# A two-layer graph network on one core: sixth weight tile in half loads, two bands of weights on the other queue

## Chip, cores and metric

One core of one Trainium2 chip. The metric is the device time of one execution in microseconds (us), the median of several runs. The times of the kernel before are 142.82, 142.35 and 141.67 us.

## The reference

A graph attention layer with sixteen heads over 96 nodes, a residual and a layernorm, then a second graph layer with scalar attention, again with residual and layernorm. Cut to what is computed:

```python
q = x @ wq.T + bq;  k = x @ wk.T + bk;  v = x @ wv.T + bv            # x: 96 x 1024, weights 1024 x 1024, f32
q2, k2, v2 = (q @ wiq.T + biq), (k @ wik.T + bik), (v @ wiv.T + biv)  # as 16 heads of 64
scores = einsum('hnd,hmd->hnm', q2, k2) / 8 + mask                    # mask from 3168 edges and their types
out = einsum('hnm,hmd->hnd', softmax(scores), v2) @ wo.T + bo
x = layernorm(x + out)
h = x @ W                                                             # W: 1024 x 1024
e = exp(-leaky_relu((h @ a_l)[src] + (h @ a_r)[dst], 0.1))
h_prime = segment_sum(e * h[dst], src) / (segment_sum(e, src) + 1e-5)
x = layernorm(x + elu(h_prime))
```

Eight matrices of 4 MB each are read, 34 MB in all with the small inputs.

## The kernel before

**Tiles.** The seven matrices of the first layer are streamed in the order wq, wk, wiq, wik, wv, wiv, wo, each as four tiles of 256 output rows, 1 MB each: tiles 0 to 27 (wq 0 to 3, wk 4 to 7, ..., wiv 20 to 23, wo 24 to 27). A tile lands in `raw`, which has six slots (`NRAW`), slot `tile % 6`. VectorE transposes it in 32 x 32 blocks into `wt`, six slots too, in two halves of 128 output rows (`transpose_tile`, line 651), and TensorE multiplies each half from there (line 924 for wq, wk, wiq, wik, wv; line 938 for wiv; line 1029 for wo, the output projection). The eighth matrix, W of the second layer, goes to `gat_w_sb` in four more units of 1 MB (28 to 31) that are put between the tiles: `UNITS` is the order of all 32 units.

**Loads and queues.** A tile is loaded in four bands of 32 partitions (256 KB each, `load_bands`, line 312). Bands 0 and 1 (`EVEN_BANDS`) are issued by SyncE on its queue, bands 2 and 3 (`ODD_BANDS`) by ScalarE on its own. SyncE runs through `UNITS` with nothing else to do; for tiles from 6 on it waits until VectorE has emptied the slot (`wt_ready`). ScalarE issues its bands between its other work, a few after each evacuation (`LOADS_AT`: after the evacuation of tile 0 it issues tile 5, after tile 1 tile 6, after tile 2 tile 7, ...; the last three tiles of wo by hand, lines 584, 587, 589).

**Half loads.** The first five tiles (`HALVED_LOADS`) are loaded in two halves of their output rows, each half in four bands of 128 KB (`load_half`, line 323), with a semaphore for each half (`first_in`), so that VectorE can start on a half while the other is under way. `half_bands` says which bands of a half go to which queue: two each, but where `SP_MORE` has an entry SyncE takes one more. Before, that is the second half of tile 3 alone. Later tiles count on one semaphore for each slot (`raw_in`), and VectorE waits for the whole tile.

**Beside the stream.** From tile 6 to tile 11 VectorE also compares edge keys (line 662, eight comparisons after tile 6) that TensorE spreads after tiles 4 to 7 (line 949). ScalarE adds the bias while it evacuates each tile's product from PSUM (`evacuate`, line 513), places the destinations of the edges (lines 537, 540), computes the softmax's exponentials (line 522), adds up rows of products for the second layer (line 531) and evacuates the transposed probabilities (line 548). After tile 23 VectorE scales two banks of probabilities, the last (line 755) after tile 24; TensorE transposes them (line 1041), mixes the heads (line 1012) and starts the output projection (line 1029).

Of the kernel before, what the change touches and what calls it, by code (L numbers as in the profile page):

```python
# [30 lines left out]
def build(nc, x, src, dst, edge_type_5, etw, wq, bq, wk, bk, wv, bv, wiq, biq, wik, bik, wiv, biv, wo, bo,  # L31
# [32 lines left out]
    TILES = TPM * len(STREAM)  # L64
    T_WQ, T_WK, T_WIQ, T_WIK, T_WV, T_WIV, T_WO = [TPM * m for m in range(7)]
# [19 lines left out]

    MASK_AT = (18, 20, 21, 22)

    HALVED_LOADS = 5
    X_ROWS = 56
    SP_MORE = {(3, 1): 2}  # L90

    LOADS_AT = {0: (5,), 1: (6,), 2: (7,), 3: (8, 9), 4: (10,), 5: (11,), 6: (12,), 7: (W_UNITS[0],), 8: (13,), 9: (14,),
                10: (15,), 11: (W_UNITS[1],), 12: (16, 17), 13: (18,), 14: (19, 20), 15: (21,), 16: (W_UNITS[2],),
# [2 lines left out]
    EVEN_BANDS, ODD_BANDS = (0, 1), (2, 3)  # L96

    def matrix_of(tile):
        return tile - tile % TPM

    ctx = ExitStack()
    with ctx:
# [6 lines left out]
        def sem(name):  # L109
            return ctx.enter_context(nc.semaphore(name))  # L110
# [98 lines left out]
        edge_in, edge_low_in, etw_in = sem("edge_in"), sem("edge_low_in"), sem("etw_in")  # L209
        first_in = [[sem(f"first_in{tile}{j}") for j in range(2)] for tile in range(HALVED_LOADS)]  # L210
        gat_w_in = [sem(f"gat_w_in{g}") for g in range(4)]
# [87 lines left out]
        def load_bands(queue, tile, bands):  # L299

            m, slot, rows = matrix_of(tile), tile % NRAW, tile_rows(tile)
            if tile >= NRAW:
                queue.wait_ge(wt_ready, 2 * (tile - NRAW + 1))
            for a in bands:
                to = raw[32 * a:32 * a + 32, slot, :].rearrange("p (c i) -> p c i", c=8)
                if m == T_WIV:
                    for pair in range(2):
                        queue.dma_start(to[:, 4 * pair:4 * pair + 4, :],  # L308
                                        head_rows(tile, pair)[:, :, 256 * a:256 * a + 256]
                                        ).then_inc(raw_in[slot], 16)  # L310
                else:
                    queue.dma_start(to, rows[:, :, 256 * a:256 * a + 256]).then_inc(raw_in[slot], 16)

        def half_bands(tile, j):
            first = SP_MORE.get((tile, j), 1) + 1
            return tuple(range(first)), tuple(range(first, 4))

        def load_half(queue, tile, j, bands):

            rows = STREAM[tile // TPM].rearrange("(A j t b) i -> t j b A i", A=4, j=2, t=TPM, b=32)[tile % TPM]  # L320
            for a in bands:
                to = raw[32 * a:32 * a + 32, tile, :].rearrange("p (A j i) -> p j A i", A=4, j=2)
                queue.dma_start(to[:, j], rows[j, :, :, 256 * a:256 * a + 256]  # L323
                                ).then_inc(first_in[tile][j], 16)

        def load_gat_w(queue, g, bands):

            gw = gat_w.rearrange("(a k b) n -> a b k n", a=4, k=KC)
            ks = slice(KC // 2 * (g // 2), KC // 2 * (g // 2) + KC // 2)
            for q in range(2 * (g % 2), 2 * (g % 2) + 2):  # L330
                cols = slice(TR * q, TR * q + TR)
                for a in bands:
                    queue.dma_start(w_cols[32 * a:32 * a + 32, ks, cols], gw[a, :, ks, cols]  # L333
                                    ).then_inc(gat_w_in[g], 16)

        def load(queue, unit, bands):

            if unit < TILES:
                load_bands(queue, unit, bands)
            else:  # L340
                load_gat_w(queue, unit - TILES, bands)
# [3 lines left out]
        @block.sync  # L345
        def _(sp):
            sp.dma_start(x_nodes[0:X_ROWS, :], x[0:X_ROWS, :]).then_inc(x_in, 16)
            for tile in range(HALVED_LOADS):
                for j in range(2):
                    load_half(sp, tile, j, half_bands(tile, j)[0])  # L350
            for unit in UNITS[HALVED_LOADS:]:
                load(sp, unit, EVEN_BANDS)
            for half in range(2):
                sp.wait_ge(final_ready, half + 1)
                cols = OUT_PARTS[half]
                sp.dma_start(out[:, cols], final[:, cols]).then_inc(out_done, 16)
            sp.wait_ge(out_done, 32)
# [121 lines left out]
        def _(act):  # L479
# [13 lines left out]
            for g in range(2):  # L493
                act.wait_ge(xT_psum, g + 1)
                nc.scalar.activation(xT[:, 4 * g:4 * g + 4, :], misc[g][:, 0:4 * N].rearrange(
                    "p (c n) -> p c n", c=4), ACT.Copy).then_inc(xT_ready, 1)
            for tile in range(2, HALVED_LOADS):
                for j in range(2):
                    load_half(act, tile, j, half_bands(tile, j)[1])
            act.wait_ge(bias_psum, 1)  # L500
# [17 lines left out]
            def exps(b):  # L518

                act.wait_ge(masked_ready, BANK_ORDER.index(b) + 1)  # L520
                for hh in HEADS_OF[b]:
                    nc.scalar.activation(probs[:, hh, :], probs[:, hh, :], ACT.Exp,
                                         bias=col(NMAX + 4 * b + slot_of(hh)),
                                         accum_out=col(ROWSUM + 4 * b + slot_of(hh))).then_inc(probs_ready, 1)

            def add_up(turns):

                for turn in turns:
                    k, side = POOL_SIDES[turn]
                    act.wait_ge(wa_prod_ready, turn + 1)  # L530
                    nc.scalar.activation(rooms[turn % 3], rooms[turn % 3], ACT.Copy,  # L531
                                         accum_out=wa[:, k, side:side + 1]).then_inc(wa_ready, 1)
# [24 lines left out]
            for tile in range(T_WIV):  # L557
                evacuate(tile, tile)
                if tile == 2:
                    act.wait_ge(edge_psum, 1)  # L560
                    nc.scalar.activation(edge_cols[:, :, :], misc[3][0:EP, 0:4 * EC].rearrange(
                        "p (k c) -> p k c", k=4), ACT.Copy).then_inc(edge_cols_ready, 1)
                if tile == GAT_A_AT:
                    act.wait_ge(gat_a_psum, 1)
                    nc.scalar.activation(gat_a_cols[:, :], wide[1][:, 0:NA], ACT.Copy).then_inc(gat_a_cols_ready, 1)
                for unit in LOADS_AT.get(tile, ()):
                    load(act, unit, ODD_BANDS)
                if tile == 3:
                    act.wait_ge(edge_cols_ready, 1)
                    act.wait_ge(pool_const, 1)  # L570
                for g in DST_GROUPS.get(tile, ()):
                    place_dst(g)
                if tile == 10:

                    act.wait_ge(etw_pre, 1)
                    link(nc.scalar.activation(etw_a[:, :], etw_a[:, :], ACT.Exp))
                    nc.scalar.activation(etw_a[:, :], etw_a[:, :], ACT.Ln, bias=1.0).then_inc(etw_ln, 1)
                add_up(SUMS_AT.get(tile, ()))
                if tile == 18:
                    exps(0)  # L580
            exps(2)
            add_up((6,))
            exps(1)
            load(act, T_WO + 1, ODD_BANDS)
            add_up((7,))
            evacuate_v2(0)
            load(act, T_WO + 2, ODD_BANDS)
            exps(3)
            load(act, T_WO + 3, ODD_BANDS)
            add_up((8,))  # L590
            evacuate_probsT((0, 2))
            add_up((9, 10))
# [32 lines left out]
        def _(dve):  # L625
# [9 lines left out]
            def transpose_tile(tile):  # L635
                m, slot, to = matrix_of(tile), tile % NRAW, tile % NWT
                arrived[slot] += 0 if tile < HALVED_LOADS else 128 if m == T_WIV else 64
                if arrived[slot]:
# [3 lines left out]
                for j in range(2):  # L642
                    if tile < HALVED_LOADS:
                        dve.wait_ge(first_in[tile][j], 64)
# [519 lines left out]
```

## Time and profile before

| | |
|---|---|
| median of three runs | 142.35 us (141.67 to 142.82) |
| the profiled execution's own time | 142.43 us |
| its span, first to last instruction | 140.7 us |
| TensorE (PE) busy | 125.0 us, 89% |
| VectorE (DVE) busy | 104.0 us, 74% |
| GpSimd (POOL) busy | 74.8 us, 53% |
| ScalarE (ACT) busy | 53.5 us, 38% |
| moved by DMA | 34.71 MB, mean 247 GB/s |
| granted TensorE clock, mean | 0.99 |

PE, DVE, ACT, POOL and SP are the engines TensorE, VectorE, ScalarE, GpSimd and SyncE; ACTq and SPq are the instructions that ScalarE and SyncE issue to their DMA queues. Times of the trace count from the first instruction. The profiled execution's time is longer than its span by what lies around the instructions. An idle time is followed by what ended it.

### The profile page before, as it was taken

How to read it: one execution, taken by the hardware profiler on the slowest of the kernel's cores; microseconds unless marked ns; L12 is line 12 of the kernel's file. 1: busy time of each engine (PE TensorE's matmuls, PEld its weight loads, DVE VectorE, ACT ScalarE, POOL GpSimd, SP SyncE). 2: the span in 40 equal slices, each digit the busy share in tenths (PEclk: the TensorE clock that was granted, in tenths of full speed). 3: DMA queues.
4: the chain of work that ended last, by engine and by line, in shares of the span. 5: the costliest groups of instructions: out<-in, count | busy, mean ns of one | idle time of the engine just before them, and what ended most of it. 6: DMA issues, size and time to landing. Idle time of an engine off the chain costs nothing.

```text
span 140.7 us, 3937 instructions
## 1 busy us (share of the span) xinstructions
PE 125.0 (89%) x1598; PEld 111.7 (79%) x1598; DVE 104.0 (74%) x207; ACT 53.5 (38%) x158; POOL 74.8 (53%) x76
## 2 busy tenths in 40 slices
PE   5767998969999999999999997997979999999910
PEld 5656987958899999999999994775769998877810
DVE  0266657389999998999779998848788975745362
ACT  3110320286576221102164169999293000252210
POOL 6997699999300029005949529889998000100010
PEclk9999999999999999999999999999999999999995
DMA  4999999999999999999999999999990000000003
GB/s 91 257 276 320 343 260 342 332 345 347 350 348 348 336 301 349 347 337 347 349 348 347 346 348 346 345 347 351 346 282 20 5 0 5 0 0 0 0 0 112
DMA packets 36554, 34.71 MB, mean 247 GB/s; under 512 B 3360, under 2 KB 36328, under 8 KB 36536
## 3 DMA queue, kind: packets, MB, share of 16 engines
q1 hardware_dynamic: 18262, 17.54, 41.4%
q10 hardware_dynamic: 17730, 16.82, 39.2%
q8 instruction: 12, 0.20, 0.6%
q0 software_dynamic: 544, 0.12, 0.5%
q14 instruction: 6, 0.05, 0.1%
HBM read 34.06 MB, written 0.39 MB: 245 GB/s over the span
## 4 chain that ended last, share of the span: by engine, by line
PE 46%; DMA 25%; issue 12%; DVE 6%; ACTq 5%; ACT 3%; POOLq 0%; POOL 0%; DVEq 0%
PE acc L924 31%; DMA raw<-in_L_gnn_wo 10%; DMA raw<-in_L_gnn_wk 10%; PE misc L1029 8%; DMA raw<-in_L_gnn_wq 6%; DVE wt L651 3%; ACTq L333 2%; ACTq L308 2%; ACTq L323 2%; PE wide L980 1%; PE acc L1070 1%; PE misc L996 1%; DVE small L720 1%; PE misc L949 1%; ACT wa_prod L531 1%
## 5 line engine op out<-in xcount | busy, mean ns | idle before, releaser
L651 DVE STREAM_TRANSPOSE wt<-raw 128x1024 f32<-128x1024 f32 x56 | 66.7, 1223 | 16.5 <-DMA raw<-in_L_gnn_wq 7.1
L924 PE MATMUL acc<-xT,wt 128*64 128x96 f32 (+1 forms) x576 | 40.5, 258 | 4.0 <-DVE wt L651 3.7
L924 PEld LDWEIGHTS acc<-xT,wt 128*64 128x64 f32 (+1 forms) x576 | 38.1, 155 | 6.8 <-DVE wt L651 3.3
L455 POOL TENSOR_TENSOR wa_prod<-gat_w_sb,gat_a_all 128x1024 f32<-128x1024 f32 x10 | 21.6, 2182 | 14.3 <-DMA gat_w_sb<-in_L_gnn_W 8.3
L938 PE MATMUL wide<-wt,vT 128*96 128x256 f32 x64 | 14.7, 383 | 1.7 <-ACT vT L513 1.0
L476 POOL TENSOR_TENSOR small<-small 96x1 f32<-96x1 f32 x2 | 1.1, 568 | 27.0 <-DVE small L724 27.0
L938 PEld LDWEIGHTS wide<-wt,vT 128*96 128x96 f32 x64 | 10.1, 163 | 5.4 <-ACT vT L513 1.4
L924 PE MATMUL acc<-kT,wt 128*64 128x96 f32 (+1 forms) x192 | 13.2, 257 | 0.0
L924 PE MATMUL acc<-qT,wt 128*64 128x96 f32 (+1 forms) x192 | 13.1, 258 | 0.0
L924 PEld LDWEIGHTS acc<-qT,wt 128*64 128x64 f32 (+1 forms) x192 | 12.6, 155 | 0.4
L924 PEld LDWEIGHTS acc<-kT,wt 128*64 128x64 f32 (+1 forms) x192 | 12.6, 155 | 0.3
L531 ACT ACTIVATE wa_prod<-wa_prod 128x1024 f32<-128x1024 f32 x10 | 10.5, 1049 | 5.5 <-issue 3.9
L1029 PE MATMUL misc<-qT,wt 128*64 128x96 f32 x256 | 11.0, 247 | 0.6 <-issue 0.6
L1029 PEld LDWEIGHTS misc<-qT,wt 128*64 128x64 f32 x256 | 10.7, 137 | 0.9 <-DVE qT L761 0.8
L455 POOL TENSOR_TENSOR scratch<-gat_w_sb,gat_a_all 128x1024 f32<-128x1024 f32 x4 | 8.7, 2185 | 1.0 <-DMA gat_w_sb<-in_L_gnn_W 1.0
L537 ACT ACTIVATE apart<-node_ids,edge_cols 128x96 f32<-128x96 f32 x25 | 7.2, 362 | 4.9 <-issue 4.9
L441 POOL TENSOR_SCALAR edge_work<-edge_work 128x25 f32<-128x25 f32 x1 | 0.3, 295 | 15.3 <-DVE scratch L662 15.3
L513 ACT ACTIVATE k2T<-acc,biasT 128x96 f32<-128x96 f32 x8 | 2.3, 336 | 13.0 <-PE acc L924 7.7
L662 DVE SCALAR_TENSOR_TENSOR scratch<-misc,edge_cols,later 128x128 f32<-128x128 f32 x25 | 7.0, 336 | 0.0
L438 POOL TENSOR_SCALAR probs<-probs 128x2400 bf16<-128x2400 bf16 x1 | 6.3, 6297 | 0.1
L597 ACT ACTIVATE mean_rows<-misc 128x96 f32<-128x96 f32 x1 | 0.3, 251 | 15.0 <-PE misc L1123 15.0
L1070 PE MATMUL acc<-gat_w_sb,vT 128*96 128x256 f32 (+1 forms) x32 | 5.9, 330 | 0.0
(172 smaller groups left out, 172.4 us busy)
## 6 DMA issues: line engine op xcount, KB each, us to landing
raw<-in_L_gnn_wq SPq DMA_DIRECT2D x17, 128.0 KB, 8.2
raw<-in_L_gnn_wiq SPq DMA_DIRECT2D x8, 256.0 KB, 10.7
raw<-in_L_gnn_wiq ACTq DMA_DIRECT2D x8, 256.0 KB, 11.0
raw<-in_L_gnn_wik SPq DMA_DIRECT2D x8, 256.0 KB, 11.1
raw<-in_L_gnn_wik ACTq DMA_DIRECT2D x8, 256.0 KB, 10.1
gat_w_sb<-in_L_gnn_W SPq DMA_DIRECT2D x16, 128.0 KB, 9.5
gat_w_sb<-in_L_gnn_W ACTq DMA_DIRECT2D x16, 128.0 KB, 9.2
raw<-in_L_gnn_wv SPq DMA_DIRECT2D x8, 256.0 KB, 10.7
```

Source lines behind the costliest of these rows:

```text
L308: queue.dma_start(to[:, 4 * pair:4 * pair + 4, :], head_rows(tile, pair)[:, :, 256 * a:256 * a + 256]).then_inc(raw_in[slot], 16)
L323: queue.dma_start(to[:, j], rows[j, :, :, 256 * a:256 * a + 256]).then_inc(first_in[tile][j], 16)
L438: nc.gpsimd.tensor_scalar(src_hot, src_hot, 0.0, None, ALU.is_equal).then_inc(src_hot_ready, 1)
L455: nc.gpsimd.tensor_tensor(rooms[turn % 3], w_cols[:, k, :], gat_a_all[:, side, :], ALU.mult).then_inc(wa_prod_ready, 1)
L531: nc.scalar.activation(rooms[turn % 3], rooms[turn % 3], ACT.Copy, accum_out=wa[:, k, side:side + 1]).then_inc(wa_ready, 1)
L537: last = nc.scalar.activation(apart[:, j, :], node_ids[:, :], ACT.Square, scale=-1.0, bias=edge_cols[:, 1, DG * g + j:DG * g + j + 1])
L651: nc.vector.transpose(o, i).then_inc(wt_ready, 1)
L662: last = nc.vector.scalar_tensor_tensor(out=junk[0:EP, at + j * EP:at + (j + 1) * EP], in0=misc[g % 4][0:EP, j * EP:(j + 1) * EP], scalar= ...
L924: last = nc.tensor.matmul(acc[turn % 2][c:c + cols, j * N:(j + 1) * N], wt[:, slot, at:at + cols], rhs[:, k, :], start=(k == 0), stop=(k = ...
L938: last = nc.tensor.matmul(wide[t // 2][0:N, (t % 2) * TR:(t % 2 + 1) * TR], vT[:, k, :], wt[:, slot, k * TR:(k + 1) * TR], start=(i == 0), ...
L1029: last = nc.tensor.matmul(misc[2 + t // 2][c:c + PROJECT_COLS, i * N:(i + 1) * N], wt[:, tile % NWT, at:at + PROJECT_COLS], oT[:, k, :], s ...
L1070: last = nc.tensor.matmul(acc[part][0:N, 0:cols.stop - cols.start], yT[:, k, :], gat_w_sb[:, k, cols], start=(k == 0), stop=(k == KC - 1))
```

## The change

Three things are changed. Tile 5, the sixth, is loaded in halves as tiles 0 to 4 are (`HALVED_LOADS = 6`); ScalarE issues its part where it issued the whole bands before, after the evacuation of tile 0, and `load` has a branch for it. The second half of tile 4, the fifth, has three of its bands on SyncE's queue and one on ScalarE's (`SP_MORE`). Of the last tile, 27, SyncE loads band 0 alone (`SP_FEWER`), and ScalarE bands 1, 2 and 3.

```diff
-    HALVED_LOADS = 5
+    HALVED_LOADS = 6
     X_ROWS = 56
-    SP_MORE = {(3, 1): 2}
+    SP_MORE = {(3, 1): 2, (4, 1): 2}
+    SP_FEWER = (27,)
...
         def load(queue, unit, bands):
 
-            if unit < TILES:
+            if unit < HALVED_LOADS:
+                for j in range(2):
+                    load_half(queue, unit, j, half_bands(unit, j)[1])
+            elif unit < TILES:
                 load_bands(queue, unit, bands)
...
             for unit in UNITS[HALVED_LOADS:]:
-                load(sp, unit, EVEN_BANDS)
+                load(sp, unit, EVEN_BANDS[0:1] if unit in SP_FEWER else EVEN_BANDS)
...
-            for tile in range(2, HALVED_LOADS):
+            for tile in range(2, HALVED_LOADS - 1):
...
-            load(act, T_WO + 3, ODD_BANDS)
+            load(act, T_WO + 3, EVEN_BANDS[1:2] + ODD_BANDS)
```

SyncE's order in the first tiles, before (a 32x4x256 load is a band of a half tile, a 32x8x256 load a band of a whole one; `in_L_gnn_wk` is wk):

```order
L347 DMA x_nodes<-in_x 56x1024
L323 DMA raw<-in_L_gnn_wq 32x4x256 x17
L323 DMA raw<-in_L_gnn_wk 32x4x256 x4
L312 DMA raw<-in_L_gnn_wk 32x8x256 x6
L312 DMA raw<-in_L_gnn_wiq 32x8x256 x8
L312 DMA raw<-in_L_gnn_wik 32x8x256 x2
```
And in the changed kernel:

```order
L351 DMA x_nodes<-in_x 56x1024
L324 DMA raw<-in_L_gnn_wq 32x4x256 x17
L324 DMA raw<-in_L_gnn_wk 32x4x256 x9
L313 DMA raw<-in_L_gnn_wk 32x8x256 x4
L313 DMA raw<-in_L_gnn_wiq 32x8x256 x8
L313 DMA raw<-in_L_gnn_wik 32x8x256 x2
```
SyncE's first bands of wk were four of tile 4 and then six whole ones (tiles 5, 6, 7); they are five of tile 4 and four of tile 5, and then four whole ones (tiles 6 and 7).

ScalarE's order in the first tiles, from the loads of tiles 2 to 4 to the loads of tile 7, before:

```order
L323 DMA raw<-in_L_gnn_wq 32x4x256 x7
L323 DMA raw<-in_L_gnn_wk 32x4x256 x4
L501 ACTIVATE biasT<-misc 128x56
L513 ACTIVATE qT<-acc,biasT 128x96 x2
L312 DMA raw<-in_L_gnn_wk 32x8x256 x2
L513 ACTIVATE qT<-acc,biasT 128x96 x2
L312 DMA raw<-in_L_gnn_wk 32x8x256 x2
L513 ACTIVATE qT<-acc,biasT 128x96 x2
L561 ACTIVATE edge_cols<-misc 128x100
L312 DMA raw<-in_L_gnn_wk 32x8x256 x2
```
And in the changed kernel:

```order
L324 DMA raw<-in_L_gnn_wq 32x4x256 x7
L324 DMA raw<-in_L_gnn_wk 32x4x256 x3
L505 ACTIVATE biasT<-misc 128x56
L517 ACTIVATE qT<-acc,biasT 128x96 x2
L324 DMA raw<-in_L_gnn_wk 32x4x256 x4
L517 ACTIVATE qT<-acc,biasT 128x96 x2
L313 DMA raw<-in_L_gnn_wk 32x8x256 x2
L517 ACTIVATE qT<-acc,biasT 128x96 x2
L565 ACTIVATE edge_cols<-misc 128x100
L313 DMA raw<-in_L_gnn_wk 32x8x256 x2
```
Of tile 4 three bands are left instead of four, and behind the evacuation of tile 0 (the first two `qT<-acc` rows) stand four half bands of tile 5 in place of two whole ones.

ScalarE's order around the last loads of wo, before:

```order
L312 DMA raw<-in_L_gnn_wo 32x8x256 x2
L531 ACTIVATE wa_prod,gat_w_sb<-wa_prod 128x1024
L554 ACTIVATE late<-wide 96x512
L312 DMA raw<-in_L_gnn_wo 32x8x256 x2
L522 ACTIVATE probs,small<-probs,small 96x96 x4
L312 DMA raw<-in_L_gnn_wo 32x8x256 x2
L531 ACTIVATE scratch,gat_w_sb<-scratch 128x1024
L548 ACTIVATE late<-misc 96x384 x2
L531 ACTIVATE wa_prod,gat_w_sb<-wa_prod 128x1024 x2
```
And in the changed kernel:

```order
L313 DMA raw<-in_L_gnn_wo 32x8x256 x2
L535 ACTIVATE wa_prod,gat_w_sb<-wa_prod 128x1024
L558 ACTIVATE late<-wide 96x512
L313 DMA raw<-in_L_gnn_wo 32x8x256 x2
L526 ACTIVATE probs,small<-probs,small 96x96 x4
L313 DMA raw<-in_L_gnn_wo 32x8x256 x3
L535 ACTIVATE scratch,gat_w_sb<-scratch 128x1024
L552 ACTIVATE late<-misc 96x384 x2
L535 ACTIVATE wa_prod,gat_w_sb<-wa_prod 128x1024 x2
```
The load of tile 27 behind the last four exponentials has three bands instead of two; the row sum, the evacuation of the transposed probabilities and the rest follow in the same order.

## Rows read from the trace of the kernel before

**Rows 1.** the page: busy time and share of each engine, and GB/s in 40 slices
```profile
PE 125.0 (89%) x1598; PEld 111.7 (79%) x1598; DVE 104.0 (74%) x207; ACT 53.5 (38%) x158; POOL 74.8 (53%) x76
...
GB/s 91 257 276 320 343 260 342 332 345 347 350 348 348 336 301 349 347 337 347 349 348 347 346 348 346 345 347 351 346 282 20 5 0 5 0 0 0 0 0 112
```

**Rows 2.** the chain that ended last: start us, us, what
```profile
14.88 13.46 DMA raw<-in_L_gnn_wk
...
85.28 14.02 DMA raw<-in_L_gnn_wo
...
103.56 1.54 PE misc L1029 x32
```

**Rows 3.** the view of DMA issues: line, engine, count, KB each, median us to landing
```profile
out<-late SPq DMA_DIRECT2D x1, 240.0 KB, 2.4
```

**Rows 4.** busy time in stretches; the last columns are PEclk, DMA share, GB/s
```profile
14.00:18.00 4.00, 4.00 (x50) 3.85 (x51) 2.61 (x3) 1.36 (x5) 2.60 (x6) 1.00 1.12 335
...
28.00:46.00 18.00, 16.80 (x219) 14.99 (x218) 17.26 (x52) 12.86 (x41) 8.29 (x2) 1.00 1.10 347
46.00:50.00 4.00, 4.00 (x69) 3.91 (x70) 4.00 (x11) 0.57 (x2) 0.00 (x0) 1.00 1.11 313
...
86.00:104.00 18.00, 15.52 (x116) 11.20 (x116) 13.30 (x25) 14.96 (x51) 16.87 (x10) 1.00 1.10 345
```

**Rows 5.** the page, DMA queues (q1 SyncE's, q10 ScalarE's): packets, MB, share
```profile
q1 hardware_dynamic: 18262, 17.54, 41.4%
q10 hardware_dynamic: 17730, 16.82, 39.2%
```

**Rows 6.** timeline, DVE, 0 to 45: start us, us, what [idle before <-releaser]
```profile
21.90 1.25 DVE L651 STREAM_TRANSPOSE wt<-raw 128x1024 f32<-128x1024 f32 x1 [1.44 <-DMA raw<-in_L_gnn_wq]
...
24.86 1.25 DVE L651 STREAM_TRANSPOSE wt<-raw 128x1024 f32<-128x1024 f32 x1 [0.26 <-DMA raw<-in_L_gnn_wk]
28.36 2.37 DVE L651 STREAM_TRANSPOSE wt<-raw 128x1024 f32<-128x1024 f32 x2 [2.26 <-DMA raw<-in_L_gnn_wk]
31.11 2.37 DVE L651 STREAM_TRANSPOSE wt<-raw 128x1024 f32<-128x1024 f32 x2 [0.37 <-DMA raw<-in_L_gnn_wk]
...
35.54 2.37 DVE L651 STREAM_TRANSPOSE wt<-raw 128x1024 f32<-128x1024 f32 x2
```

**Rows 7.** timeline, PE, 0 to 45
```profile
27.95 0.60 PE L949 MATMUL misc<-wa_prod,spread_weight 64*128 64x512 bf16 x2
29.75 3.78 PE L924 MATMUL acc<-xT,wt 128*128 128x96 f32 x32 [1.20 <-DVE wt L651]
...
34.00 2.86 PE L924 MATMUL acc<-xT,wt 128*64 128x96 f32 x64
...
37.33 3.81 PE L924 MATMUL acc<-xT,wt 128*128 128x96 f32 x32
```

**Rows 8.** the tile raw: duration ns min/median/max, first and last start us
```profile
L312 ACTq DMA_DIRECT2D raw<-in_L_gnn_wo x8: 318/402/1337, 84.9 to 93.9; - x8
```

**Rows 9.** timeline, ACT, 0 to 45
```profile
17.12 0.34 ACT L513 ACTIVATE qT<-acc,biasT 128x96 f32<-128x96 f32 x1 [2.03 <-PE acc L924]
```

**Rows 10.** timeline, DVE, 74 to 122
```profile
94.81 2.37 DVE L651 STREAM_TRANSPOSE wt<-raw 128x1024 f32<-128x1024 f32 x2 [1.79 <-DMA raw<-in_L_gnn_wiv]
...
99.33 2.37 DVE L651 STREAM_TRANSPOSE wt<-raw 128x1024 f32<-128x1024 f32 x2 [1.49 <-DMA raw<-in_L_gnn_wo]
...
106.44 4.61 DVE L651 STREAM_TRANSPOSE wt<-raw 128x1024 f32<-128x1024 f32 x4
```

**Rows 11.** timeline, PE, 74 to 122
```profile
87.84 8.01 PE L938 MATMUL wide<-wt,vT 128*96 128x256 f32 x36 [0.97 <-ACT vT L513]
...
97.24 1.97 PE L938 MATMUL wide<-wt,vT 128*96 128x256 f32 x8 [0.72 <-DVE wt L651]
99.14 0.87 PE L1012 MATMUL acc<-late 96*32 96x96 f32 x32
```

**Rows 12.** timeline, ACT, 74 to 122
```profile
96.22 0.86 ACT L548 ACTIVATE late<-misc 96x384 f32<-96x384 f32 x2
```


## The prediction

> **What bounds the kernel now.** I read the page first. TensorE is busy 89% of the span, and from the second to the twenty-ninth of forty slices the DMA engines move between 257 and 351 GB/s, mostly near 347 [rows 1]. So two things run almost without a gap, and the question is which of them sets the end. A share does not tell, and I went to the chain that ended last. Two of its pieces are waits for a weight load: 13.46 us for the sixth tile (tile 5, of wk), which ends at 28.34, and 14.02 us for a load of wo, which lands at 99.30 [rows 2]. After 103.56 the chain is matrix multiplies and then the short chain of the second layer, with no load in it.
>
> The length of those two pieces is queueing. The write of the result, 240 KB that find empty queues, needs 2.4 us from issue to landing [rows 3]. The engines' rate between 28 and 104 us confirms it: 347 GB/s in 28:46 and 345 in 86:104 [rows 4]. When a tile lands is therefore decided by how many bytes stand ahead of it, and hardly by when its load is issued. The two queues are served alike: the one with 17.54 MB took 41.4% of the sixteen engines' time, the one with 16.82 MB 39.2%, the same per byte within 2% [rows 5]. Half of 347 is 174 GB/s for each, so a band of half a tile (131 KB) is worth 0.75 us of one queue.
>
> **The early place.** VectorE transposes a tile as two halves of some 1.2 us. The rows of 21.90 and 24.86 are second halves of tiles 3 and 4, and tile 5, which must land whole, starts at 28.36 after 2.26 us of waiting; tile 6 starts at 31.11 after 0.37, and tile 7 at 35.54 with no wait for a load [rows 6]. Between the end of tile 6's transposes (33.48) and 35.54 stand eight key comparisons, 2.06 us. TensorE ends its work on tile 4 with two matmuls at 28.55, waits 1.20 us and starts tile 5 at 29.75, tile 6 at 34.00, tile 7 at 37.33 without another wait [rows 7]. So 1.20 us is all that the first part of the change can win.
>
> *Half loads of tile 5.* Each queue gets tile 5's first half, then its second. The bytes do not change. With 128 KB loads in the queues the rate was 335 GB/s in 14:18, against 347 later [rows 4]; if all of that difference came from the smaller loads it would cost 3.5% of the 3.0 us that tile 5 takes, 0.1 us; I take 0. ScalarE issues four loads where it issued two, SyncE likewise. An issue takes ScalarE's queue 0.40 us at the median and 1.34 at the most [rows 8], so 0.8 us more stands behind the evacuation of tile 0. The next evacuation, at 17.12, comes after 2.03 us of idleness on ScalarE, waiting for TensorE [rows 9], which hides it. Without that cover it would be 0.8 us later, on an evacuation that TensorE needs two tiles on.
>
> *One more band of tile 4 on SyncE.* From there on SyncE's queue has 131 KB more ahead of each load and ScalarE's 131 KB less: 0.75 us later and 0.75 us earlier. SyncE's has the more bytes already (tile 3 has the same treatment), so its part lands last. The wait ahead of tile 3's second half, 1.44 us against 0.26 ahead of tile 4's [rows 6], is what such a step looks like, with part of it due to a slower stretch of the engines.
>
> Together: tile 5's first half stands 262 KB before the old end of the tile, less the 131 KB moved, so it lands 0.75 us earlier than 28.34, at 27.6; its second half at 29.1. Tile 4's second half moves from 24.86 to at most 25.6, ends at 26.85 on VectorE, and TensorE begins that half near 26.5 (half of an even tile's 2.86 us before 27.95 [rows 7]), so up to 0.35 us is lost there in the worst case and nothing in the best. Tile 5's first half is transposed at 27.6 + 1.25 = 28.85, and TensorE starts it at 28.9, 0.85 us earlier. The bounds are 1.20 (the half lands by 27.3) and 0.
>
> What is late next? Tile 6 lands 0.75 us later, at 31.85. Its first half is transposed at 33.1, and TensorE, done with tile 5 and two key matmuls at 28.9 + 4.25 = 33.15, just does not wait (4.25 is from 29.75 to 34.00 in [rows 7]). But VectorE has been moved: 31.85 + 2.37 + 2.06 = 36.28 for the start of tile 7, 37.5 for its first half, where TensorE would be at 33.15 + 3.33 = 36.5 (34.00 to 37.33). It starts tile 7 at 37.6 against 37.33 before. The 0.85 us is lost again, with 0.25 more. If tile 6 lands as before, VectorE gives 35.54 + 1.25 = 36.8, and TensorE starts at 36.85, 0.5 us earlier. At tile 7 the change is thus worth between −0.5 and +0.25 us.
>
> **What of it reaches the end.** TensorE runs into the loads again late: tile 23's transposes start at 94.81 after 1.79 us of waiting for a landing, tile 24's at 99.33 after 1.49 us [rows 10], and TensorE waits 0.97 us for an evacuation before 87.84 and 0.72 us for tile 23 before 97.24 [rows 11]. After tile 24's transposes come the scaling of the last softmax, four transposes, an evacuation, and the output projection at 103.56 [rows 2]. A lead of 0.5 us of TensorE at tile 7 only makes the wait before 97.24 longer, unless the landings move too; a loss of 0.25 fits into it. The landings depend on bytes. The total up to tile 24 is unchanged, but their split is not: if it persists, SyncE's part lands 0.75 us later. There is a place where it should be undone: in 46:50 the rate falls to 313 GB/s [rows 4], at a time when ScalarE's loads are issued after an evacuation each, while SyncE's run ahead. A queue with little to do leaves its share to the other. ScalarE's queue, 131 KB lighter, comes to that point sooner, and SyncE's catches up. I take 0 for the landing of tile 24, and +0.75 as the other end.
>
> By the Trainium skill, "DMA: Bandwidth & Descriptors", section "Queues, rings and completion order", each DMA engine takes turns among those queues for which it has work. By this rule nothing is lost while one queue is dry, and the sum keeps the 0; were each queue held to a fixed share, the sum would get the 0.75. The equal cost per byte of the two queues agrees with turns [rows 5]; no row here shows one queue alone on a busy engine.
>
> *Tile 27.* SyncE's queue gets one band (262 KB) less at its end, ScalarE's one more. With the 131 KB of the first move that leaves ScalarE's 131 KB over its old length, 0.75 us at half the rate, less if it gets SyncE's share once that is empty. Tiles 26 and 27 are transposed from 106.44 in one run of 4.61 us [rows 10], so tile 27 starts near 108.7, and TensorE wants it last of four tiles. Its first 32 matmul records take 1.54 us from 103.56 [rows 2]; 256 make some 12 us, so the last quarter starts near 112.5. By the rate tile 27 lands three tiles of 3.0 us after 99.30, at 108.4 or before; 0.75 more makes 109.15, and a transposed first half at 110.4. Hidden. ScalarE issues the added load behind two others ahead of a row sum: 0.40 to 1.34 us more [rows 8]. The evacuation of the transposed probabilities behind it, 0.86 us from 96.22 [rows 12], would end at 98.4 at the latest. TensorE's use of it is at 99.14 [rows 11]. Hidden too; with that cover gone it would cost up to 1.34 us.
>
> **The sum**, against the profiled execution's own 142.43 us (span 140.7, 1.7 around it): early −0.5 to +0.25, taken up by the wait before 97.24; landings 0 (to +0.75); issues 0. That is 142.43, 0.08 above the median of the three runs shown, so I forecast 142.3 in their terms.
>
> **Rivals.** *The lead survives (faster).* TensorE keeps 0.5 us or more from tile 7, and tile 24 lands earlier too, because the last of a tile's sixteen parts on each queue lags by the size of a load, or because ScalarE, with less in its queue, stalls less on its issues and the evacuation wait of 0.97 us shrinks. For it: VectorE started tile 5 3.50 us after tile 4's second half, both at their landing, though its bytes take 3.0 [rows 6]. Against it: the two late waits for landings. It gives 0.5 to 0.97 us: 141.3 to 141.8.
> *The band stays on SyncE's queue (slower).* The place is the landing of tile 24, the price 131 KB at 174 GB/s, 0.75 us straight into the chain; it decides if ScalarE's queue is not dry around 48 us, or its share goes unused. It gives 143.1. For it: no slice before 100 us falls far below the full rate for long, so neither queue is seen to be dry. With tile 7's 0.25 it is 143.3 at most.
> *The change does not do what it says.* Tile 5's first half is not earlier at all, since the moved band eats it; then both places are as before, 142.3 as well, with another profile.
>
> **How the numbers follow.** Forecast, within 0.4 us of 142.3: 0.54, the third rival with it. Faster: 0.25, of it 0.12 beyond 1% (1.4 us, about what a measurement of this kernel can tell from no change), for which several small waits have to go together. Slower: 0.19, of it 0.08 beyond 1% if a wait on TensorE adds to the 0.75. For what I have not thought of 0.02, half on each side. This makes faster by over 1% 0.13, within 1% 0.78, slower by over 1% 0.09. The range takes in both rivals: 141.3 to 143.2.
>
> **What would show it.** Right: tile 5's transposes in two pieces, the first at 27 to 27.7; TensorE's wait before tile 5 at 0.4 us or less; tile 6's start on VectorE at 31.8; a new wait of some tenths before tile 7; tile 24's transposes at 99.3 ± 0.3, and 37.1 us from the start of the projection to the end, as before. Wrong: tile 24's landing off by more than 0.5 us in either direction, or a wait on TensorE before 99 us for the evacuated probabilities.

## The result: slower by 1.6%, and outside the range

| | before | changed |
|---|---|---|
| median of the timed runs | 142.30 us | 143.94 us |
| lowest and highest | 141.67, 142.82 | 143.75, 145.90 |
| profiled execution, its span | 142.43, 140.7 us | 144.04, 142.3 us |

The ratio is 1.0158, with a 95% interval of 1.0111 to 1.0205. The forecast was 142.3 with a range of 141.3 to 143.2. Some executions run in a slower state, over 1.5% above the fastest of their kernel, and all ratios here, as well as the times given for e8 to e10, leave them out.

The page of the changed kernel, its busy line and the rate in forty slices (answers to [rows 1]), and its two queues (to [rows 5]):

```profile
PE 125.2 (88%) x1598; PEld 111.7 (78%) x1598; DVE 104.4 (73%) x207; ACT 53.2 (37%) x158; POOL 74.7 (53%) x76
...
GB/s 109 243 280 326 343 281 285 323 345 346 348 348 328 310 314 347 346 315 346 347 348 350 345 348 347 349 348 350 340 225 60 7 0 5 0 0 0 0 0 111
...
q1 hardware_dynamic: 18166, 17.41, 40.9%
q10 hardware_dynamic: 17890, 16.95, 40.1%
```

TensorE does the same work in a span 1.6 us longer. The rate is what differs. The slices of 17.8 to 24.9 us read 281 and 285, where they read 260 and 342 before; the three from 42.7 to 53.4 read 328, 310 and 314, where they read 348, 336 and 301. The bytes are the same 34.71 MB.

The same stretches as in [rows 4], and one more of the kernel before for comparison. Changed kernel:

```profile
20.00:28.00 8.00, 6.33 (x84) 5.92 (x86) 4.43 (x5) 2.03 (x9) 7.59 (x10) 1.00 1.12 305
28.00:46.00 18.00, 17.14 (x230) 15.08 (x227) 15.69 (x46) 11.51 (x37) 7.96 (x2) 1.00 1.10 345
46.00:50.00 4.00, 4.00 (x61) 3.91 (x61) 4.00 (x17) 1.11 (x4) 0.00 (x0) 1.00 1.10 307
50.00:54.00 4.00, 3.89 (x56) 3.73 (x51) 4.00 (x8) 0.98 (x4) 1.15 (x3) 1.00 1.11 316
54.00:86.00 32.00, 31.42 (x457) 30.30 (x456) 28.41 (x45) 9.08 (x23) 16.79 (x8) 1.00 1.10 344
```

Kernel before, for the stretches that are not in [rows 4]:

```profile
20.00:28.00 8.00, 7.13 (x101) 6.66 (x101) 4.20 (x4) 1.58 (x7) 7.59 (x10) 1.00 1.11 333
...
50.00:54.00 4.00, 4.00 (x48) 3.88 (x43) 4.00 (x7) 0.98 (x4) 2.16 (x3) 1.00 1.10 332
54.00:86.00 32.00, 32.00 (x456) 30.60 (x456) 29.18 (x49) 10.99 (x29) 17.69 (x9) 1.00 1.10 346
```

From 20 to 28 us 28 GB/s are missing for 8 us, 224 KB or 0.65 us at 347 GB/s; in 28:46 another 36 KB (345 against 347), in 46:50 24 KB, in 50:54 and in 54:86 64 KB each. That is 412 KB, 1.2 us, between 20 and 86 us.

VectorE in the early place (answers to [rows 6]), with start, length and idle time before:

```profile
21.29 1.25 DVE L655 STREAM_TRANSPOSE wt<-raw 128x1024 f32<-128x1024 f32 x1 [1.28 <-DMA raw<-in_L_gnn_wq]
...
25.86 1.25 DVE L655 STREAM_TRANSPOSE wt<-raw 128x1024 f32<-128x1024 f32 x1 [1.83 <-DMA raw<-in_L_gnn_wk]
27.32 1.25 DVE L655 STREAM_TRANSPOSE wt<-raw 128x1024 f32<-128x1024 f32 x1 [0.21 <-DMA raw<-in_L_gnn_wk]
29.13 1.25 DVE L655 STREAM_TRANSPOSE wt<-raw 128x1024 f32<-128x1024 f32 x1 [0.57 <-DMA raw<-in_L_gnn_wk]
32.12 2.37 DVE L655 STREAM_TRANSPOSE wt<-raw 128x1024 f32<-128x1024 f32 x2 [1.74 <-DMA raw<-in_L_gnn_wk]
...
36.55 2.36 DVE L655 STREAM_TRANSPOSE wt<-raw 128x1024 f32<-128x1024 f32 x2
```

Tile 4's second half is at 25.86 (24.86 before), tile 5's halves at 27.32 and 29.13 (28.36 whole), tile 6 at 32.12 (31.11), tile 7 at 36.55 (35.54). TensorE there (answers to [rows 7]):

```profile
27.16 1.54 PE L928 MATMUL acc<-xT,wt 128*64 128x96 f32 x32 [1.07 <-DVE wt L655]
...
29.17 3.81 PE L928 MATMUL acc<-xT,wt 128*128 128x96 f32 x32
...
37.94 3.78 PE L928 MATMUL acc<-xT,wt 128*128 128x96 f32 x32 [0.86 <-DVE wt L655]
```

The wait of 1.20 us before tile 5 is gone, but 1.07 us stand in the middle of tile 4 instead and 0.86 before tile 7, which starts 0.61 us later than before. Late in the kernel, VectorE (answers to [rows 10]) and TensorE (to [rows 11]):

```profile
96.59 2.37 DVE L655 STREAM_TRANSPOSE wt<-raw 128x1024 f32<-128x1024 f32 x2 [1.79 <-DMA raw<-in_L_gnn_wiv]
...
100.50 2.37 DVE L655 STREAM_TRANSPOSE wt<-raw 128x1024 f32<-128x1024 f32 x2 [0.88 <-DMA raw<-in_L_gnn_wo]
```

```profile
99.02 1.97 PE L942 MATMUL wide<-wt,vT 128*96 128x256 f32 x8 [0.59 <-DVE wt L655]
...
105.17 1.54 PE L1033 MATMUL misc<-qT,wt 128*64 128x96 f32 x32 [0.82 <-issue]
```

Tile 23 is transposed from 96.59, 1.78 us later than before, tile 24 from 100.50, 1.17 us later; the projection starts at 105.17, 1.61 us later, and from there the two kernels run alike. The whole loss is there when tile 23 lands.

### The profile page after: what moved, and what is told of

Its sections match the earlier page's. It is cut to its first block, busy times and chain, and to the rows that moved or that the text cites. A ratio compares the mean times of both kernels' runs of the same rounds, so it can differ in the third digit from the quotient of the medians.

```text
span 142.3 us, 3941 instructions
## 1 busy us (share of the span) xinstructions
PE 125.2 (88%) x1598; PEld 111.7 (78%) x1598; DVE 104.4 (73%) x207; ACT 53.2 (37%) x158; POOL 74.7 (53%) x76
## 2 busy tenths in 40 slices
DMA packets 36619, 34.71 MB, mean 244 GB/s; under 512 B 3425, under 2 KB 36393, under 8 KB 36601
## 4 chain that ended last, share of the span: by engine, by line
DMA 39%; PE 24%; issue 14%; DVE 10%; SPq 5%; ACTq 3%; ACT 2%; POOLq 0%; POOL 0%; DVEq 0%
DMA raw<-in_L_gnn_wiv 16%; DMA raw<-in_L_gnn_wk 10%; PE acc L928 10%; DMA raw<-in_L_gnn_wik 8%; PE misc L1033 8%; DVE wt L655 7%; DMA raw<-in_L_gnn_wq 5%; SPq L309 3%; ACTq L324 3%; PE wide L942 3%; SPq L313 2%; PE acc L1074 1%; DVE scratch L666 1%; PE acc L1016 1%; DVE small L724 1%
```

## The experiments

Each kernel is an edit of the kernel before or of the changed one. Ratios are to the kernel before, timed on the same chip. The theories: A, the moved band makes SyncE's queue longer; B, the half loads cost something; C, the band of tile 27 does. D came after the first four kernels (an extra band on SyncE's queue brings a stretch at two thirds of the rate), E and its rival F with it, and G last; each is told where it is tested.

**e1_band4**, the kernel before and the band of tile 4 alone:

```diff
-    SP_MORE = {(3, 1): 2}
+    SP_MORE = {(3, 1): 2, (4, 1): 2}
```

> The kernel before with one edit: the second half of tile 4 has three bands on SyncE's queue instead of two. Theory A (the moved band makes SyncE's queue 131 KB longer for all that follows, and the loads of every later tile land later): the slowdown of the change is here, ratio to the kernel before 1.005 to 1.016, tile 24's transposes start at 99.9 to 100.6 instead of 99.3. Theory B (the half loads of tile 5 slow the loads of the whole stretch): ratio 0.998 to 1.003. Theory C (the band of tile 27): the same, 1.0.

Measured: 144.98 us, ratio 1.0190 (1.0138 to 1.0243). Tile 24 is transposed from 100.79. The slowdown is in this edit. It lies above the range that A gave, and is more than its 131 KB (0.75 us) could cost as length. Its rate in forty slices:

```profile
GB/s 103 248 273 325 345 266 270 325 349 349 350 349 330 304 316 349 347 333 347 346 349 348 344 350 345 348 347 351 347 233 11 5 0 5 0 0 0 0 0 110
```

The sixth and seventh slice and the thirteenth to fifteenth are low, as in the changed kernel.

**e2_half5**, tile 5 in half loads alone (`HALVED_LOADS = 6` with the code around it, `SP_MORE` and tile 27 as before):

> The kernel before with one edit: tile 5 in half loads, both queues with two bands of each half. Theory A: no loss, a ratio of 0.993 to 1.001, and TensorE's wait of 1.2 us before tile 5 falls below 0.5. Theory B: the slowdown is here, ratio 1.005 or more, with the rate in 20:28 us down from 333 GB/s to near 305. Theory C: as A.

Measured: 142.30 us, ratio 0.9995 (0.9968 to 1.0021). B is out: 20:28 runs at 332 GB/s. TensorE's waits in it:

```profile
36.59 3.78 PE L928 MATMUL acc<-xT,wt 128*128 128x96 f32 x32 [0.83 <-DVE wt L655]
...
97.38 1.97 PE L942 MATMUL wide<-wt,vT 128*96 128x256 f32 x8 [0.71 <-DVE wt L655]
```

There is no wait at tile 5 any more; 0.83 us of it come back before tile 7, which starts at 36.59, 0.74 us earlier than before. At the end nothing is left, since tile 23 is still waited for before 97.38 (97.24 before).

**e3_tile27**, band 1 of tile 27 on ScalarE's queue alone:

```diff
-                load(sp, unit, EVEN_BANDS)
+                load(sp, unit, EVEN_BANDS[0:1] if unit == 27 else EVEN_BANDS)
...
-            load(act, T_WO + 3, ODD_BANDS)
+            load(act, T_WO + 3, EVEN_BANDS[1:2] + ODD_BANDS)
```

> The kernel before with one edit: band 1 of tile 27 on ScalarE's queue. Theories A and B: ratio 0.998 to 1.003, since it is issued after 92 us and lands behind everything that TensorE waits for. Theory C (a third load stalls ScalarE ahead of the evacuation of the transposed probabilities, or tile 27 lands too late): ratio 1.004 or more, and a wait of TensorE before the head mixing or the last quarter of the projection.

Measured: 142.54 us, ratio 1.0023 (0.9995 to 1.0050). C is out as the cause; its own price is between nothing and 0.7 us.

**e4_no_band4**, the changed kernel without the extra band of tile 4 (`SP_MORE = {(3, 1): 2}`):

> The changed kernel without its extra band of tile 4 on SyncE's queue (two bands again), half loads and tile 27 as changed. Theory A: the slowdown is gone, ratio to the kernel before 0.993 to 1.003. Theory B: it stays, 1.008 or more. Theory C: it stays in part. If the parts only hurt together, this is below 1.005 and the kernel with the band alone is too.

Measured: 142.82 us, ratio 1.0017 (0.9986 to 1.0048). The loss goes with the band. So much for which edit; the mechanism of A was still only a guess, with too small a price. The four traces have one thing in common: a dip to some 230 or 240 GB/s between 18 and 21 us, where SyncE's queue has its third band of tile 3's second half, and the kernels with the second such band have a second dip near 23. Here the kernel before around the first and the changed one around the second:

```profile
18.00:19.00 1.00, 1.00 (x28) 0.98 (x26) 0.34 (x1) 0.00 (x0) 1.00 (x1) 1.00 1.11 229
19.00:20.00 1.00, 1.00 (x26) 0.88 (x22) 0.78 (x1) 0.02 (x1) 1.00 (x1) 1.00 1.14 235
```

```profile
22.00:24.00 2.00, 1.56 (x14) 1.41 (x13) 1.75 (x2) 0.00 (x0) 1.88 (x4) 1.00 1.14 262
...
46.00:47.00 1.00, 1.00 (x12) 1.00 (x11) 1.00 (x7) 0.54 (x2) 0.00 (x0) 1.00 1.12 213
50.00:51.00 1.00, 1.00 (x30) 1.00 (x27) 1.00 (x3) 0.00 (x0) 0.00 (x0) 1.00 1.12 233
```

The two rows of the kernel before are both queues' doing. Its trace keeps a record of each packet with its queue; added up, SyncE's queue moves 116 and 119 GB/s in these two microseconds and ScalarE's 114 and 116, where each moves 175 in 16:17.

**e7_no_more**, the kernel before with no extra band:

```diff
-    SP_MORE = {(3, 1): 2}
+    SP_MORE = {}
```

> The kernel before without any extra band on SyncE's queue: the second half of tile 3 is split two and two as well. The four runs so far show a dip of the rate to some 230 GB/s whenever SyncE's third band of a half is under way: at 18:20 in all of them, and again near 23 with the band of tile 4. Theory D (an extra band on SyncE's queue brings a stretch at two thirds of the rate, 0.6 us lost to every later load): the rate in 18:20 is over 320, and the time is at most that of before, ratio 0.990 to 1.000. Theory A as first put (only the length of the queue counts, the rate does not): 18:20 stays near 232.

Measured: 140.90 us, ratio 0.9909 (0.9882 to 0.9936). D holds. The rate line:

```profile
GB/s 96 248 277 329 340 346 346 333 343 345 350 347 347 346 346 349 344 348 347 348 347 348 348 348 345 350 349 348 347 272 14 5 0 5 0 0 0 0 0 113
```

From the fifth slice to the twenty-ninth nothing is below 333. Tile 5 is transposed from 26.26, 2.1 us earlier than before, tiles 23 and 24 from 92.99 and 97.07, 1.8 and 2.3 us earlier:

```profile
26.26 2.37 DVE L651 STREAM_TRANSPOSE wt<-raw 128x1024 f32<-128x1024 f32 x2 [1.78 <-DMA raw<-in_L_gnn_wk]
...
92.99 2.37 DVE L651 STREAM_TRANSPOSE wt<-raw 128x1024 f32<-128x1024 f32 x2 [1.80 <-DMA raw<-in_L_gnn_wiv]
...
97.07 2.37 DVE L651 STREAM_TRANSPOSE wt<-raw 128x1024 f32<-128x1024 f32 x2 [1.06 <-DMA raw<-in_L_gnn_wo]
```

Bands 0 and 1 fill partitions 0 to 63, bands 2 and 3 partitions 64 to 127. With the usual split SyncE's queue writes into the lower half and ScalarE's into the upper. SyncE's third band of a half goes into the upper half, while ScalarE writes there too and nobody into the lower. That is theory E. Its rival F says that the change of the queues' positions makes the dip, wherever they write. The next three kernels leave the bytes of each queue as they are and change where it writes; which part of a matrix it reads at a moment changes with that.

**e8_same_side** and **e9_cross_side**, tiles 6 to 12; the last pair is (3, 1) in e9:

```diff
         def load(queue, unit, bands):
 
+            if 6 <= unit < 13:
+                bands = (0, 2) if bands == EVEN_BANDS else (1, 3)
             if unit < TILES:
```

> The kernel before with the bands of tiles 6 to 12 shared out anew: SyncE loads 0 and then 2, ScalarE 1 and then 3, so that each queue goes from partitions 0 to 63 to partitions 64 to 127 and back. Bytes in each queue are as before. Theory E (the rate falls when both queues write into the same half of the partitions, which is what an extra upper band on SyncE's queue does while ScalarE loads upper ones): the rate in 28:46 us falls well below 347, to between 230 and 330 by how the two queues lie to each other, and the time is over 2% longer, here or in the kernel with the opposite order (0 then 2 against 3 then 1), whichever lines the halves up. Theory F (the dip comes from the change of the queues' positions itself, not from where they write): 340 or more in both.

> As the kernel with bands 0, 2 against 1, 3, but ScalarE loads band 3 first and then band 1. Were both queues at the same place of a tile, they would never write into the same half. SyncE's is some 1.1 us of a band's 1.5 us behind, so by theory E this one should even be the slower of the two, about three quarters of the stretch on one side; the rate in 28:46 is then 230 to 290. Theory F: 340 or more, ratio 0.997 to 1.005.

Measured: 146.0 us, ratio 1.0272 (1.0234 to 1.0310), for e8, and 149.3 us, 5% over the 142.2 beside it, for e9 (one execution, for which no interval is given). The stretch 28:46 us, e8 and then e9:

```profile
28.00:46.00 18.00, 15.73 (x210) 14.39 (x211) 16.28 (x46) 12.56 (x40) 8.11 (x2) 1.00 1.11 302
```

```profile
28.00:46.00 18.00, 17.08 (x248) 15.16 (x245) 14.99 (x42) 10.57 (x33) 8.49 (x2) 1.00 1.13 253
```

302 and 253 GB/s against 347 with the same bytes in the same queues. F is out, and e9 has the lower rate, as the lag of SyncE's queue wanted it.

**e10_w_same_side**, the units of W alone (`if unit >= TILES: bands = (0, 2) if bands == EVEN_BANDS else (1, 3)`). In these units both queues read the same columns whatever the bands; a band is 256 rows of W, where in a tile it is 256 columns:

> The kernel before with the bands of the four units of W shared out as 0, 2 for SyncE and 1, 3 for ScalarE. Here both queues read the same columns of W in either case, so that what they read is alike and only the partitions that they write differ. Theory E: a dip to some 230 to 300 GB/s at each unit of W, at 60:64 and 80:92 us, and a time 0.5 to 2 us longer. Theory F, or a cause on the reading side: over 335 GB/s there and ratio 0.997 to 1.004.

Measured: 148.7 us, ratio 1.0419 (1.0370 to 1.0469), some 6 us where 2 at the most were expected. The dips are at the units of W, and the one other low slice, the sixth, is tile 3's extra band:

```profile
60.00:64.00 4.00, 4.00 (x57) 3.80 (x57) 3.02 (x6) 0.57 (x2) 0.00 (x0) 1.00 1.14 249
82.00:88.00 6.00, 6.00 (x86) 5.83 (x81) 5.25 (x10) 1.94 (x3) 0.71 (x1) 1.00 1.12 273
```

```profile
GB/s 106 254 294 324 327 306 345 330 348 349 347 347 282 274 326 348 260 270 340 347 348 344 289 272 291 272 327 351 347 301 20 7 0 4 0 0 0 0 0 107
```

The size has two parts. Tile 24 is transposed 5.5 us later than before, at 104.85. The projection starts 7.0 us later, at 110.54, and most of the difference is TensorE's clock: after a wait of 2.21 us it was granted at 0.50, that is 1.2 GHz, and eight matmul records that took 1.97 us before took 3.07:

```profile
104.85 2.37 DVE L653 STREAM_TRANSPOSE wt<-raw 128x1024 f32<-128x1024 f32 x2 [1.49 <-DMA raw<-in_L_gnn_wo]
```

```profile
102.77 3.07 PE L940 MATMUL wide<-wt,vT 128*96 128x256 f32 x8 [2.21 <-DVE wt L653]
```

```profile
104.00:106.00 2.00, 2.00 (x13) 1.01 (x15) 1.15 (x1) 1.07 (x2) 2.00 (x1) 0.50 1.11 349
```

What e8, e9 and e10 have in common is the order in which each queue writes into the two halves of the partitions. The reads change too, but in different ways: pieces 1 KB apart in the same rows in e8 and e9, rows 1 MB apart in e10. So the cause is in the partitions written, unless a cause on the reading side shows alike in both; what was expected of e10 took the reads for alike, and no kernel changed the writes with the reads left alone.

**e6_give_back5**, the changed kernel with the band given back one half tile later (`SP_MORE = {(3, 1): 2, (4, 1): 2, (5, 1): 0}`, tile 27 as before):

> The changed kernel with its extra band given back one half tile later: of tile 4's second half SyncE loads bands 0, 1, 2 and ScalarE 3, of tile 5's second half SyncE loads 0 and ScalarE 1, 2, 3. Tile 27 is as before the change. From tile 6 on both queues are exactly as long as before. Theory A (the length of SyncE's queue): ratio 0.995 to 1.004. Theory E (both queues writing into the same half of the partitions at the crossing): two crossings, one above and one below, each with a stretch near 230 GB/s, about 0.6 us each at the landings: ratio 1.005 to 1.015, the rate in 20:28 below 315 GB/s.

Measured: 143.35 us, ratio 1.0077 (1.0046 to 1.0107), 312 GB/s in 20:28. The queues are as long as before from tile 6 on, and half of the change's loss is there: A is out as the whole cause. In 46:50 it runs at the full rate, and a dip stands at 60:61 instead:

```profile
46.00:50.00 4.00, 4.00 (x68) 3.91 (x69) 4.00 (x13) 0.57 (x2) 0.00 (x0) 1.00 1.10 346
...
60.00:61.00 1.00, 1.00 (x12) 1.00 (x10) 1.00 (x1) 0.00 (x0) 0.00 (x0) 1.00 1.15 225
```

The changed kernel has 307 in 46:50 and e1 297, so the dip at that place goes with the queues' lengths. In the kernel before it is marginal: 313 in its own trace, but 346 and 343 in e3 and e4, which are no different up to there in what they put on either queue but for tile 5's half loads in e4; those two have a dip at 60:62 as e6 has. e7, with no extra band, has neither.

**e11_half5_no_more**, e2 with `SP_MORE = {}`:

> No extra band anywhere, and tile 5 in half loads. Theory E: as the kernel with no extra band (ratio 0.991), with TensorE's wait before tile 5, 0.49 us there, gone, and the late waits for landings a little longer for it: ratio 0.987 to 0.993, no slice between 14 and 92 us below 330 GB/s but for a small one near 27. Theory B (half loads cost something): 0.994 or more.

Measured: 140.68 us, ratio 0.9906 (0.9874 to 0.9938). It is faster than both kernels, and not to be told from e7. TensorE waits 0.51 us before tile 7 and 0.71 before tile 23's second part:

```profile
35.54 3.78 PE L928 MATMUL acc<-xT,wt 128*128 128x96 f32 x32 [0.51 <-DVE wt L655]
...
95.70 1.97 PE L942 MATMUL wide<-wt,vT 128*96 128x256 f32 x8 [0.71 <-DVE wt L655]
```

**e12_w0_earlier**, the changed kernel with `LOADS_AT` of tile 6 as `(12, W_UNITS[0])` and of tile 7 as `()`:

> The changed kernel, with ScalarE's part of the first unit of W issued after the evacuation of tile 6 instead of tile 7, some 4.5 us earlier. If the second loss of rate, at 44:51 us, comes from ScalarE's queue running out of loads there (theory G), so that SyncE's alone, on partitions 0 to 63, has all engines: the rate in 46:50 and 50:54 is at 335 GB/s or more instead of 307 and 316, and the time 0.4 to 0.9 us below the changed kernel's, a ratio to the kernel before of 1.009 to 1.013. If that loss has nothing to do with the queue running out: the dips stay and the ratio is 1.014 to 1.018.

Measured: 144.12 us, ratio 1.0159 (1.0133 to 1.0184), not what theory G expected. The trace says why. ScalarE's issues to its queue, and the rate us by us:

```profile
37.42 2.81 ACTq L334 DMA_DIRECT2D gat_w_sb<-in_L_gnn_W  x4
...
45.07 0.32 ACTq L313 DMA_DIRECT2D raw<-in_L_gnn_wik  x1
...
48.57 0.32 ACTq L313 DMA_DIRECT2D raw<-in_L_gnn_wik  x1
```

```profile
46.00:47.00 1.00, 1.00 (x11) 1.00 (x11) 1.00 (x7) 0.00 (x0) 0.00 (x0) 1.00 1.15 354
...
48.00:49.00 1.00, 1.00 (x18) 0.91 (x18) 1.00 (x2) 0.44 (x2) 0.00 (x0) 1.00 1.13 210
49.00:50.00 1.00, 1.00 (x31) 1.00 (x28) 1.00 (x8) 0.13 (x1) 0.00 (x0) 1.00 1.15 201
50.00:51.00 1.00, 1.00 (x30) 1.00 (x28) 1.00 (x3) 0.00 (x0) 0.00 (x0) 1.00 1.10 228
```

The dip at 45 is gone (354 GB/s in 46:47), and a longer one at 200 to 210 stands at 48:50. The unit of W issued earlier is used up earlier, and the next load is still bound to an evacuation: ScalarE issues nothing from 40.2 to 45.07. The packet records, added up by queue, show the queue run low: 94 GB/s in 47:48, 32 and 26 in 48:50, while SyncE's moves 225 and then 178 and 175. So SyncE's queue takes over the missing share for a moment, and then the total falls although SyncE's has loads. G's cause holds, its cure does not: the gap has moved. In 50:51 both queues move alike again, 117 and 112, still at the low rate; why it outlasts the gap is open.

**e13_act_more**, the mirror (`SP_MORE = {(3, 1): 0}`):

> The mirror of the kernel before's extra band: of tile 3's second half SyncE loads band 0 alone, and ScalarE bands 1, 2 and 3. Theory E: a stretch near 230 GB/s at 17 to 20 us as with the extra band on SyncE's queue, because ScalarE writes band 1 while SyncE writes a lower band too, and a time above that of the kernel with two bands each, ratio to the kernel before 0.996 to 1.006. Theory A (SyncE's queue is the one that is late, and a shorter one helps): ratio 0.990 or less, no dip.

Measured: 142.23 us, ratio 1.0016 (0.9997 to 1.0034). Against e7 the band costs again some 1.1% (1.0016 to 0.9909, from two sets of runs). The dip is at 17:18, one microsecond where the kernel before has two:

```profile
16.00:17.00 1.00, 1.00 (x17) 0.91 (x16) 0.00 (x0) 0.28 (x2) 0.00 (x0) 1.00 1.10 347
17.00:18.00 1.00, 1.00 (x28) 0.96 (x24) 0.60 (x1) 0.29 (x2) 0.25 (x1) 1.00 1.14 218
18.00:19.00 1.00, 0.46 (x11) 0.30 (x9) 0.64 (x1) 0.00 (x0) 0.91 (x2) 1.00 1.10 319
```

So it does not matter whose queue has the extra band, nor which half it is. What matters is that both queues are in one half.

## Why the prediction was wrong

*What bounds the kernel* held. The landings of tiles 23 and 24 set the end, the time from the projection to the end did not change, and e2 shows it from the other side: 0.74 us won on TensorE at tile 7 are worth nothing at the end.

*Half loads of tile 5* held: no cost of their own (e2: 0.9995). That they started at 27.32 and 29.13, where 27.6 and 29.1 were forecast, is in part luck. This trace was 0.6 us ahead of the one before at tile 3's second half (21.29 against 21.90), and that made up for the 0.65 us of the dip at 22:24, which was not in the sum.

*The early place* held in its order and was a little short in size. Tile 6 at 32.12 (31.85 forecast), tile 7 on VectorE at 36.55 (36.28), on TensorE at 37.94 (37.6). The wait in tile 4 was 1.07 us where at most 0.35 was allowed: its second half came 1.0 us later than before and not 0.75, though the trace was ahead, and TensorE was done with the first half at 26.09 and not near 26.5.

*Tile 27* held: ratio 1.0023, an interval that touches 1.

*What reaches the end* is the step that failed. It took for granted that the engines' rate is a fixed 347 GB/s however the bytes are split, so that a moved band only moves the split, and put 0 for the landing of tile 24. The landing came 1.17 us later, and that of tile 23 1.78. The rate was 347 only while each queue wrote into its own half of the partitions; when both queues are in one half it is 218 to 235. The step also said that "a queue with little to do leaves its share to the other". In e12 it does for about a microsecond (225 GB/s on SyncE's queue), and then the total is 201 to 228. The band of tile 4 brings the first case at 22 to 24 us. By making ScalarE's queue 131 KB shorter it also brings the second at 46 and 50 us: by the packet records ScalarE's queue runs low ahead of both dips, with 67 GB/s against SyncE's 240 in 45:46 and 129 against 219 in 49:50. The dip at 22:24 costs 0.65 us, all the lower rates from 20 to 86 us 1.2.

The queues did even out, as forecast. Added up by queue, the packet records put the end of the bytes up to tile 23 at 92.8 us on SyncE's queue and 93.0 on ScalarE's in the kernel before, and at 93.8 and 94.0 in the changed one. Both are 1.0 us late, the missing rate less a small lead at 20 us, and neither is behind the other. The other 0.8 of the 1.78 us lie between these bytes and the start of the transposes, and what makes them stays open.

The rival "the band stays on SyncE's queue" had the right edit and the right sign, at 0.75 us for what measured 1.6. Its mechanism is not borne out: the queues are even at tile 23, and e6 gives the band back and loses 0.8% all the same. That e6 loses half as much as the changed kernel says that the queues' lengths have a price too; no run has it by itself. The row that should have told is in front of the prediction. The wait of 1.44 us before tile 3's second half [rows 6], with the low slice of the page around it (260 in [rows 1]), is the same event as the one that was being added. It was read as "a slower stretch of the engines" that the band happened to meet, and the band was its cause. Likewise the 313 GB/s of 46:50 [rows 4] was read as the place where the queues even out for free; they do even out, but not for free.

The rule of the Trainium skill on turns ("DMA: Bandwidth & Descriptors", "Queues, rings and completion order") was used for the 0, and the measurement goes against that use: taking turns keeps the engines busy (their share is 1.11 to 1.15 in the dips and 1.10 outside), but not their rate. The rule that bears on it is in another page of the Trainium skill, "SBUF — State Buffer", section "Door 1: The DMA port swizzle": partitions 0 to 63 are reached by eight of the sixteen ports, 64 to 127 by the other eight. Half of the 435 GB/s that the page gives for all is an estimate of 218 for one half. The rows of the dips lie about it: 210 and 201 in e12, 229 and 235 in the kernel before, 213 and 233 in the changed one, 218 in e13. No view shows the ports themselves.

## What to carry to other kernels

A stream that is shared out over two queues by partitions should have both halves of the partitions in flight at every moment; evening out bytes between the queues across the middle costs a stretch at two thirds of the rate, here some 0.65 us in missing bytes for a dip of two microseconds, and 1% to 2% of the kernel for one band (e13 against e7, and e1). A rate that dips for two microseconds beside an irregular line of the schedule is to be taken for that line's doing until it is shown otherwise. And where landings set the end, a wait that is taken from the engine in front of them is moved, not saved.

## What the runs showed of the hardware

Two queues writing into the same half of the partitions move 218 to 235 GB/s, against 347 for one half each, with the engines as busy as ever (shares of 1.11 to 1.14). Both queues slow down alike: 116 and 114 GB/s in 18:19 of the kernel before. Over a long stretch the rate goes by how the queues lie to each other: 302 and 253 GB/s for the two orders of the same bands. That it is the partitions written rests on e8, e9 and e10 together, since the reads change in each. A gap in one queue costs the same third of the rate or a little more (201 to 228 GB/s in e12, of which SyncE's queue moves 178 and 175 in 48:50); that the half that SyncE writes is then the limit is argued, and no kernel with one queue alone was run. 1 MB in 128 KB loads moved as fast as in 256 KB loads (332 against 333 GB/s in 20:28). And in e10 TensorE's granted clock was 0.50 (1.2 GHz) in 104:106, after 2.21 us of waiting before 102.77.
